# One timetable for gathers, blocks and attention jobs of a fused graph-and-attention layer, with its tails spread evenly

### What is the reference?

```python
# x: (8, 1024, 128) f32, adj: (8, 1024, 1024) int32, about 16 neighbours a row
x = x + gnn(adj, layernorm(x)); x = x + ffn(layernorm(x))

def gnn(A, X):                       # per node: max over its first 25 neighbours' rows
    vals, idx = top_k(where(A != 0, -arange(N), -inf), 25)
    agg = X[idx] (rows of missing neighbours -inf).max(axis=2)
    agg = where(degree <= 25, maximum(agg, 0), agg)
    return relu(concat([X, agg]) @ W + b)

def ffn(x):                          # 4 heads of 32, 4 query experts per head
    sx = per-head projection of x; k, v from sx; q = 4 expert projections of sx
    att = softmax(q @ k.T * sqrt(32) + causal)       # (8, 4 heads, 4 experts, 1024, 1024)
    out = att @ v, 0 where sx == 0
    mixed = sum over experts of out * softmax(gate(out))
    resid = sx[arange(4), arange(4)]                 # from batches 0 to 3 alone
    hn = layernorm(mixed + resid)                    # "tail": two small layers, a layernorm,
    hx = layernorm(fc2(relu(fc1(hn))) + hn)          # a gate over heads
    return hx * softmax(hx @ fgate)
```

### Which lines change?

The modelled times are made anew; no instruction is added, dropped or altered, only the order within each engine.

- Gathers were placed at a fixed 31.3 us each. Now each gather, block chain and job is modelled together: a gather also waits for the aggregation two tiles before and for the block that frees its slot of the eight-slot ring agg, and a block's chain is placed no earlier than 18 us before the last q of the block two before it.
- The modelled cost of an attention column goes from 0.00335 to 0.0038 us.
- Ranking goes from 10.6 and 13.5 us per tile for 15 tiles, and an even spread up to the third gather from the end, to 10.6 us per tile until it is 15 tiles ahead, and then follows the gathers.
- Tails: each was placed 50 us behind the one before or at the end of its block; now it also has an evenly spaced earliest time, from the residuals to 100 us before the end of the last block's mixing.

```diff
--- before.py
+++ after.py
@@ -87,69 +87,86 @@
     def at(tau, *stage):
         TIMES.append((tau, len(TIMES), stage))
 
-    GATHER, GATHER0 = 31.3, 25.0
-    gathered = lambda g: GATHER0 + GATHER * (g + 1)
-    COL_US = 0.00335
+
+
+    GATHER, COL_US = 31.3, 0.0038
+    SPREAD = 1.6
+    ROW = 7.5
     RANK = 2 * ROUNDS + 2
     AGG = 5
-
-    AHEAD = IDX - 1
-    rank_time = [8 + 10.6 * min(g, 2) + 13.5 * max(0, min(g, AHEAD) - 2) for g in range(TILES)]
-    for g in range(AHEAD + 1, TILES):
-        rank_time[g] = rank_time[AHEAD] + (gathered(TILES - 3) - 8 - rank_time[AHEAD]) * (g - AHEAD) / (TILES - 1 - AHEAD)
-    at(46, "setup", 0)
-    for g in range(TILES):
-        step = 1.15 if g < 3 else 1.4 if g < AHEAD else 3.2
-        at(max(0.0, rank_time[g - 2] + 1.3) if g >= 2 else 0.1 * g, "adj_load", g)
-        for s in range(RANK):
-            at(rank_time[g] + step * s, "rank", g, s)
-        at(gathered(g - 1), "gather", g)
-        for s, d in enumerate((3, 5.5, 7.2, 8.4, 9.4)):
-            at(gathered(g) + d, "agg", g, s)
-    for b in range(B):
-        t0 = gathered(T * b - 1) - (25 if b else 20)
-        for d, name in ((-8 if b else -6, "pre_load"), (0, "pre_stat"), (5, "pre_rstd"), (6, "pre_nm"),
-                        (7, "pre_norm"), (10, "pre_store")):
-            at(t0 + d, name, b)
-
-    start, end, ready, loaded, maxima = {}, {}, {}, {}, {}
-    SPREAD = 1.6
-    ROW = 7.5
-    for f, (b, lo, hi) in enumerate(BLOCKS):
-        a = gathered(T * b + hi - 1) + 10.5
+    AGG_AT = (3, 5.5, 7.2, 8.4, 9.4)
+    start, end, ready, loaded, maxima, asked, turned = {}, {}, {}, {}, {}, {}, {}
+    gathered = {-1: 25.0}
+    block_of = {T * b + t: f for f, (b, lo, hi) in enumerate(BLOCKS) for t in range(lo, hi)}
+
+    def gather_up_to(last):
+        for g in range(len(gathered) - 1, last + 1):
+            done = max(gathered[g - 1], gathered.get(g - 2, 0) + AGG_AT[-1] + 0.6 if g >= 2 else 0) + GATHER
+            if g >= 8:
+
+                done = max(done, turned[block_of[g - 8]] - AGG_AT[-1] + 0.6)
+            gathered[g] = done
+            at(done - GATHER, "gather", g)
+            for s, d in enumerate(AGG_AT):
+                at(done + d, "agg", g, s)
+
+    def block_chain(f):
+        b, lo, hi = BLOCKS[f]
+        gather_up_to(T * b + hi - 1)
 
         chain = (("row_load", -12, -12), ("xn_t", -6, -6), ("xn_c", -5.6, -5.2), ("agg_t", 0.3, 2.5), ("agg_c", 0.8, 3.1),
                  ("gnn", 2, 5), ("x2", 2.6, 5.7), ("x2_store", 4, 8), ("stat", 4, 7.5), ("rstd", 5.5, 10), ("nm", 6.5, 11.5),
                  ("norm", 7, 12.5), ("xn2_t", 8.5, 17), ("xn2_c", 9, 17.7), ("sx", 10.5, 20), ("sx_c", 11, 20.7),
                  ("sx_lo", 13, 23.5), ("sx_store", 13.5, 25), ("v", 13, 24), ("v_c", 13.5, 24.7))
+        a = gathered[T * b + hi - 1] + 10.5
+        if f >= 2:
+
+            a = max(a, asked[JOB[f - 2, NH - 1]] - 18)
+        turned[f] = a + 2.5
         for name, *d in chain:
             at(a + d[min(b, 1)], name, f)
         ready[f] = a + (14, 26)[min(b, 1)]
+
     q, load = 0, 0
     for j, (f, n) in enumerate(JOBS):
-        if True:
-            q = max(ready[f], start.get(j - 2, 0) - 6, q + 2)
-            for d, name in ((0, "q"), (0.5, "q_hi"), (2, "q_lo"), (3.2, "q_store")):
-                at(q + d, name, j)
-            load = max(q + 7, end.get(j - 3, 0) + 0.3, load)
-            at(load, "qk_load", j)
-            units = MAXU[max_from[j]:max_from[j + 1]]
-            need = sum(k * cols * 0.00125 + 0.3 for _, _, _, k, cols, _ in units)
-            loaded[j] = load + 8
-            maxima[j] = max(maxima.get(j - 1, 0), loaded[j]) + 1.15 * need
-            start[j] = max(end.get(j - 1, 0), maxima[j] + ROW)
-            at(start[j] - ROW + 0.8, "row_t", j)
-            at(start[j] - ROW + 1.4, "row_c", j)
-            at(start[j] - ROW + 2.0, "row_in", j)
-            at(max(start.get(j - 1, 0) + 4, ready[f] + 4), "rep_load", j)
-            t = start[j]
-            for g in range(group_from[j], group_from[j + 1]):
-                for u in range(unit_from[g], unit_from[g + 1]):
-                    at(t, "score", u)
-                    t += COL_US * EXPU[u][2] * EXPU[u][3]
-                at(t + 1.7, "pv", g)
-            end[j] = t
-            at(t + 3, "out_o", j)
+        if n == 0:
+            block_chain(f)
+        q = max(ready[f], start.get(j - 2, 0) - 6, q + 2)
+        asked[j] = q
+        for d, name in ((0, "q"), (0.5, "q_hi"), (2, "q_lo"), (3.2, "q_store")):
+            at(q + d, name, j)
+        load = max(q + 7, end.get(j - 3, 0) + 0.3, load)
+        at(load, "qk_load", j)
+        units = MAXU[max_from[j]:max_from[j + 1]]
+        need = sum(k * cols * 0.00125 + 0.3 for _, _, _, k, cols, _ in units)
+        loaded[j] = load + 8
+        maxima[j] = max(maxima.get(j - 1, 0), loaded[j]) + 1.15 * need
+        start[j] = max(end.get(j - 1, 0), maxima[j] + ROW)
+        at(start[j] - ROW + 0.8, "row_t", j)
+        at(start[j] - ROW + 1.4, "row_c", j)
+        at(start[j] - ROW + 2.0, "row_in", j)
+        at(max(start.get(j - 1, 0) + 4, ready[f] + 4), "rep_load", j)
+        t = start[j]
+        for g in range(group_from[j], group_from[j + 1]):
+            for u in range(unit_from[g], unit_from[g + 1]):
+                at(t, "score", u)
+                t += COL_US * EXPU[u][2] * EXPU[u][3]
+            at(t + 1.7, "pv", g)
+        end[j] = t
+        at(t + 3, "out_o", j)
+
+    rank_time = [max(8 + 10.6 * g, gathered[g - IDX + 1] + 8 if g >= IDX else 0) for g in range(TILES)]
+    at(46, "setup", 0)
+    for g in range(TILES):
+        step = 1.15 if rank_time[g] == 8 + 10.6 * g else 3.2
+        at(max(0.0, rank_time[g - 2] + 1.3) if g >= 2 else 0.1 * g, "adj_load", g)
+        for s in range(RANK):
+            at(rank_time[g] + step * s, "rank", g, s)
+    for b in range(B):
+        t0 = gathered[T * b - 1] - (25 if b else 20)
+        for d, name in ((-8 if b else -6, "pre_load"), (0, "pre_stat"), (5, "pre_rstd"), (6, "pre_nm"),
+                        (7, "pre_norm"), (10, "pre_store")):
+            at(t0 + d, name, b)
     mixed_at = {}
     for f in range(NB):
         t = end[JOB[f, NH - 1]]
@@ -188,10 +205,13 @@
         last = max(ready[f] for f in RES_BLOCKS if BLOCKS[f][1] == lo)
         at(last + 5, "res", r)
         at(last + 5.6, "res_c", r)
+
     t0 = 0
+    res_at = max(ready[f] for f in RES_BLOCKS) + 12
     for f in range(NB):
         need_res = [r for r in RES_BLOCKS if BLOCKS[r][1] < BLOCKS[f][2] and BLOCKS[f][1] < BLOCKS[r][2]]
-        t0 = max(t0 + 50, mixed_at[f], max(ready[r] for r in need_res) + 12)
+        t0 = max(t0 + 50, mixed_at[f], max(ready[r] for r in need_res) + 12,
+                 res_at + (mixed_at[NB - 1] - 100 - res_at) * f / (NB - 1))
         for name, *d in TAIL:
             at(t0 + d[f == NB - 1], name, f)
```

### What does the profiler show before the change?

How to read it: one execution, slowest core, us unless ns; L and a number is a source line. 1 busy time by engine, 2 the same in 40 slices (tenths; PEclk the granted TensorE clock), 3 DMA queues, 4 the chain that set the end, 5 groups by cost and what they waited for, 6 DMA issues and landing times.

```text
span 2681.9 us, 33854 instructions
## 1 busy us (share of the span) xinstructions
PE 2006.7 (75%) x10791; PEld 1018.4 (38%) x10860; DVE 1872.2 (70%) x2739; ACT 1688.0 (63%) x3928; POOL 1636.3 (61%) x1632
## 2 busy tenths in 40 slices
PE   0027667775888788878888788787888888888885
PEld 0014334342444344434444444344444444444442
DVE  8868687667677677857677587867777687745542
ACT  0016456664776667756676678666777677777872
POOL 7777777777777677675655657765766666600000
PEclk9986668785888789878887789888888798899996
DMA  4467564656665556555554556656655556532210
GB/s 111 88 128 155 110 132 86 131 118 146 124 140 122 122 123 136 133 113 116 126 127 96 122 124 140 124 123 125 130 117 136 112 122 126 99 93 62 70 35 20
DMA packets 203208, 305.80 MB, mean 114 GB/s; under 512 B 44596, under 2 KB 103416, under 8 KB 203032
## 3 DMA queue, kind: packets, MB, share of 16 engines
q0 software_dynamic: 51200, 104.96, 27.3%
q1 hardware_dynamic: 151832, 198.68, 26.2%
HBM read 239.48 MB, written 62.95 MB: 113 GB/s over the span
## 4 chain that ended last, share of the span: by engine, by line
PE 36%; DVE 24%; ACT 13%; issue 11%; POOL 10%; DMA 5%; SPq 1%; another core or an unknown queue 0%; ACTq 0%; DVEq 0%; POOLq 0%
POOL fetched L554 10%; DVE mx L1066 8%; PE PVO L874 7%; PE MX L831 6%; ACT MX L665 6%; PE G L858 5%; DVE fetched L1024 4%; PE PVO L771 3%; ACT probs L654 3%; DVE top L1012 3%; DVE score L1014 3%; PE G L816 2%; DMA k_st<-sx_cols 2%; PE MX L838 1%; DMA q_cols<-q_hl 1%
## 5 line engine op out<-in xcount | busy, mean ns | idle before, releaser
L554 POOL DMA_INDIRECT fetched<-table,index x1600 | 1623.4, 1015 | 704.1 <-issue 479.1
L1066 DVE TENSOR_REDUCE mx<-MX 128x1 fp32r<-128x896 f32 (+6 forms) x704 | 721.4, 1026 | 458.0 <-PE MX L838 430.4
L654 ACT ACTIVATE probs<-G 128x512 f32<-128x512 f32 (+1 forms) x1216 | 682.1, 578 | 416.2 <-PE G L861 220.4
L665 ACT ACTIVATE MX<-MX,mx 128x128 f32<-128x128 f32 (+7 forms) x1024 | 736.5, 724 | 227.9 <-DVE mx L1066 225.3
L831 PE MATMUL MX<-k_st,q_st 96*128 96x512 f32 (+3 forms) x1536 | 546.4, 444 | 195.7 <-ACT MX L665 165.8
L858 PE MATMUL G<-q_st,k_st 97*128 97x512 f32 (+3 forms) x1536 | 621.6, 453 | 91.8 <-ACT probs L654 17.2
L771 PE MATMUL PVO<-still 128*128 128x256 bf16 x1440 | 433.3, 301 | 25.9 <-DMA k_st<-sx_cols 23.9
L874 PE MATMUL PVO<-probs,v_sb 128*32 128x512 f32 (+3 forms) x3072 | 387.5, 581 | 30.0 <-ACT probs L654 22.5
L831 PEld LDWEIGHTS MX<-k_st,q_st 96*128 96x128 f32 x1536 | 287.2, 225 | 291.3 <-ACT MX L665 230.5
L858 PEld LDWEIGHTS G<-q_st,k_st 97*128 97x128 f32 x1536 | 299.4, 214 | 156.0 <-ACT probs L654 30.3
L771 PEld LDWEIGHTS PVO<-still 128*128 128x128 bf16 x1440 | 150.8, 105 | 430.0 <-issue 391.1
(11 more groups left out here) (150 smaller groups left out, 1520.1 us busy)
## 6 DMA issues: line engine op xcount, KB each, us to landing
q_st<-q_cols SPq DMA_DIRECT2D x192, 256.0 KB
adj_t<-in_adj SPq DMA_DIRECT2D x64, 512.0 KB
q_cols<-q_hl SPq DMA_DIRECT2D x64, 512.0 KB
fetched<-table,index POOLq DMA_INDIRECT x1600
rep<-sx_cols SPq DMA_DIRECT2D x256, 64.0 KB
k_st<-sx_cols SPq DMA_DIRECT2D x192, 64.0 KB
sx_cols<-sx_hl SPq DMA_DIRECT2D x16, 512.0 KB, 4.1
xa<-in_x SPq DMA_DIRECT2D x8, 512.0 KB, 6.2
```

Source lines behind the costliest of these rows:

```text
L554: pool.indirect_dma_start(fetched[k % 2][:, r, :], None, table[k // T][:, :], bass.IndirectOffsetOnAxis(ap=index[:, k % IDX, r:r + 1], axi ...
L654: act.activation(probs[k % NP][:, 0:ne * w], gbank("score", k)[:, 0:ne * w], ACT.Exp)\
L665: last = act.activation(MX[k % 2][:, base:base + n_cols], MX[k % 2][:, base:base + n_cols], ACT.Exp, bias=mx[j % 2][:, e, t:t + 1].bitcast ...
L1066: dve.tensor_reduce(mx[j % 2][:, e0:e0 + ne, t], src, AX.X, ALU.max, negate=True).then_inc(mx_dve, 1)
```

### How fast was the old version?

| | us |
|---|---|
| median of 3 runs | 2683.26 |
| lowest, highest | 2670.07, 2686.22 |
| profiled execution, its span | 2683.74, 2681.9 |

### What did the forecast say?

No single engine bounds the middle; attention, slowed by whatever shares VectorE and TensorE, sets the end. Late gain 63 us, less 25 to 30 at the front, plus 5 for tails: about 40 us less, 2642 us, 8 in 10 between 2570 and 2715.

### Did it help?

Slower: a run takes 1.1% more time than it did.

The changed kernel takes 2711.22 us (median; 2710.15 to 2712.66) against 2676.66 us for the kernel before on the same chip: ratio 1.0114, 95% interval 1.0084 to 1.0143, about 30 us slower. The prediction was 2642 us, faster.

A forecast was written before the change was run, and what follows sets the result against it.

The forecast's parts named there:

- Ranking early: Last 400 to 450 us of the gather stretch: 130 us of VectorE work leaves, attention gains about 32 exponentials, 63 us.
- the front: Start of the kernel: about five extra ranking tiles ahead of or around the first block delay its chain 25 to 30 us.
- The rate read as free: After ranking and gathers end: attention does 99 exponentials in 150 us, 198 per 300; the late stretch gets halfway there.
- Gathers ahead of attention: Gather stretch: gathers that run ahead of attention save a little, most of it hidden; no size given.
- The tails: Tails leave a cluster and are spread, same work, last three behind their own blocks: 5 us gain.
- The other outcome that was named: Front-loaded ranking overruns, holding first aggregations and maxima; heavier middle cancels the late gain: 2720 us; slower given 0.18.
- the heavier middle: Middle of the kernel, in the slower outcome: it slows attention as much as the late stretch gains.

### Why was the prediction wrong?

**The main cause.** The change has three parts: ranking runs earlier, the tails are spread, and attention is modelled slower, by the column constant of 0.0038 us for 0.00335. The earlier ranking alone made the kernel faster, 0.9908 of the time before (95% interval 0.9870 to 0.9946), about 25 us. The whole change took 1.0114 (1.0084 to 1.0143), 2711 us for 2677. What turned the gain into a loss is above all the slower modelled attention: with that constant alone put back, the whole change took 1.0028 (1.0008 to 1.0048), 23 us less. It cost in every pair of kernels that differ in it alone: 0.9% there, 0.7% beside the spread tails (1.0074 to 1.0144), 2.4% beside the early ranking (0.9908 to 1.0149).

The spread tails cost 0.74% by themselves and 1.2%, 32 us, beside the early ranking (0.9908 to 1.0028). With the slower column in place they cost nothing more: without them the whole change took 1.0149, not less. And the early ranking, taken out of the whole change, left 1.0144, so that it is worth only 0.3% there, within the intervals. So the parts do not add, and a part's share depends on what else has been changed. Of the eight combinations of the three parts one, the slower column by itself, was not run.

**Ranking early: right in direction, smaller in size.** The prediction said that ranking moved off the last stretch would let attention, counted by its 1216 softmax exponentials, go from 153 to about 175 per 300 us and gain 63 us, less 25 to 30 us at the front, so 33 to 38 us. With the earlier ranking alone attention did 164 and 169 in the two stretches from 1700 to 2300 us, 28 more than before (333 for 305), and the kernel was 25 us faster. The front cost about what was said: the changed kernel had done 97 exponentials for 110 by 500 us, 26 us at the pace that followed, and with the first fifteen tiles at their old pace and the others ranked ten tiles ahead of the gathers the whole change took 2690.5 us, a ratio of 1.0033 for 1.0114, or 22 us.

**The failed step** is that this gain was carried over to the whole change ("if attention there goes from 153 to about 175 per 300 us"), with the tails at 5 us of gain and the job times at nothing. VectorE became as free as foretold (163 us busy of 300, for 222), but attention went to 157 from 2000 to 2300 us. A free VectorE was not enough: in seven of the kernels it was busy for 162 to 171 us in that stretch, and attention did anything from 147 (gather and column both modelled slower) to 169. With the old column the spread tails took up the relief: from 1700 to 2300 us the early ranking alone did 333 exponentials, with the spread tails added 309, the kernel before 305. The whole change did 309 too, and 318 with its tails put back.

The rate read as free, 99 exponentials in 150 us at the end of the kernel before, was read too simply as well. That stretch had no gathers, and a granted TensorE clock of 0.97 of full speed (a mean over its two levels, 1.2 and 2.4 GHz); the changed kernel in the same stretch, again without ranking and gathers, was granted 0.90 and did 93.

**The job times**, the places in the order that the modelled column gives to the attention jobs, were not priced. With the column at 0.0038 us the order places other work differently among the attention stages, and this costs before any tail runs: 391 exponentials by 1100 us, where the same kernel with the constant put back did 407 and took 2685 us.

**Gathers ahead of attention** were to save a little. They ended 158 us earlier and saved nothing: attention did 742 exponentials from 500 to 2000 us beside them, as many as before, and the stretch behind the last gather grew by 187 us.

**The tails** were to give 5 us, on the ground that the work is the same. Alone in the kernel before they cost 0.74%. The kernel before starts seven of them between 1100 and 1700 us and four from 1700 to 2300; the spread makes it six and six, and attention did 294 exponentials in the later stretch for 305. That those two tails took the time is the likely reading, not shown apart.

**The other outcome that was named**, 2720 us, was that early ranking holds up the first blocks and the heavier middle slows attention as much as the late stretch gains. It came close in its time and was half right in its reason: in the whole change the front loss was never made up (13 exponentials behind at 500 us, 8 at 2300), but the heavier middle took nothing, 742 exponentials from 500 to 2000 us for 741. It did not name the column, which the runs show to cost most.

**What stays open** is by which stage the slower column costs. Shown is that it is not the ratio of gathers to columns (with the gather stretched too the kernel took 2784 us) and not the bunched row maxima (spread again, 2721 us). The new rule that holds a block's chain back behind the jobs is not the early loss either. Worked out from the build, with the slower column it moves the chains of block 6, by 4 us, and of blocks 8 and 10 to 15, by 28 to 123 us; of these only block 6's had come by 1100 us, when the 16 exponentials were gone. In the kernel with the gather stretched too, the slowest of all, it moves none. With the old column it moves none.

Two things go with the column. The exponentials' wait for their scores is 462 to 492 us in all six kernels with 0.0038 and 386 to 420 us in all five with 0.00335. And the change is not quite one of order alone: the kernel issues filler matmuls, on zeros, beside maxima and scores where a product with v is under way, and the new order has 1474 of them for 1440, 10 us more of TensorE at 301 ns each. (The kernel before with its maxima bunched had 1486 and took 2704 us.) Both are companions and not shown causes; neither was tried apart.

### What carries over to other kernels?

A change of several parts to a static order needs a price for each part, one whose only effect is a model constant included: here putting that constant back returned 23 us, nearly as much as the best part had won by itself (25 us). Before counting the relief of an engine as gain, ask what else the change moves into the relieved stretch, and whether that engine is what the work waits for. Work that leaves a stretch pays only if what remains there can move faster. One guess, not tested here: in a timetable of bulk work and fixed latencies, a slower model of the bulk places less real work within every fixed distance.

### What was not expected of the hardware?

Nothing in the instructions themselves: the gather took 1017 ns (1015 before), the maxima of the ranking 1222 ns (1220), the replacement 1209 ns (1208). Eleven orders of the same instructions, all but the filler matmuls (1440 to 1486 of them), lay between 2657 and 2784 us, 4.8% apart, with VectorE busy for 1870 to 1885 us in all of them, ScalarE 1675 to 1689 and TensorE 1986 to 2049.
